# Attention scores over 32 rows of packed keys, and expert products in plain float32

## The chip, the cores and the metric

The kernel runs on one core of a Trainium2 chip. The core has TensorE (matrix products into PSUM), VectorE, ScalarE and GpSimd, and SyncE, which here only issues DMAs. The metric is the device time of one execution in microseconds, the median of the runs.

## What is computed

Input x has 8 batches of 512 rows with 128 features. The layer norm xn goes two ways, and the results are multiplied and added to x.

```
q, k, v = xn @ Wq, xn @ Wk, xn @ Wv            # 16 query heads of 8, 8 key heads of 8
probs   = softmax(q4 @ k4.T / sqrt(8))         # per batch and head: 512 x 512
a_dot   = probs @ v4
a_mem   = (elu(q) @ memory) / (elu(q) @ memory_norm)
s       = a_dot * (1 - w) + a_mem * w
top 2 of 8 experts a row, softmax of the two logits
expert  = gelu(xn @ w1[e].T + b1[e]) @ w2[e].T + b2[e]      # 128 -> 512 -> 128
out     = x + s * silu(mixed experts)
```

## The kernel before, in words

**Attention.** The work is cut into 32 units (8 batches x 4 groups of 4 query heads). A unit needs 16 tiles of 128x512 scores twice. Once queries lie on the partitions: `scores` (L916-926) writes a tile to bank 0 or 1 and VectorE's `maxima` (L732-740) reduces it to the negated row maximum. Once keys lie on the partitions, with the maximum as two more rows of the product: `probabilities` (L901-914) writes to bank 4 or 5 and ScalarE's `exps` (L555-563) takes the exponential. `sums` (L928-938) multiplies four exponentiated tiles with the values; its four products write 32 partitions each. The operands are float32r, split into a high and a low part: head j's query rows (24 of data, 2 of maxima) lie at partitions 32j of `q_stack`. Its keys lie at the same rows of `k_zero[:, pair, j, :]`, whose other 96 rows are zero, so that each product runs over 128 rows and only those of head j count. Tile n of a unit is query block n // 4 and head n % 4, in both uses.

**Steps.** `unit_loop` runs 34 steps. In step st the maxima of unit st are finished (tiles 4 to 15), the probabilities and sums of unit st-1 are made, the output of unit st-2 is turned by four transposes (`output`, L1001-1009), and the first four maxima tiles of unit st+1 are made. Every engine has its own program in this order, and waits on counters. TensorE's order is written out in `step` (L940-1120): for c = 0 to 3 come probability, score, probability, then an insertion, probability, score, probability, score, and often `sums`; behind c = 3 come hidden matmuls and the first scores of the next unit. A probability waits for the exponential two tiles back, a score for the maximum two tiles back.

**Experts.** Rows are scattered by GpSimd into slots sorted by expert; 20 blocks of 512 slots (two halves of 256, each with an expert) are worked off in steps 4 to 23, with the end of a block in the step behind. In step st SyncE loads weights, biases and rows of the next block (`load_block`, L331-342). The weights go to one buffer `w_raw`; GpSimd splits them into `w_hi` and `w_lo` (L458-473), and the next load waits for that (`w_split`). TensorE turns the rows (four transposes to bank 2, L1072), ScalarE copies them to `x_hi` and VectorE subtracts to `x_lo` (L787). `hidden(f)` (L944-956), f = 0 to 3, makes for each half three float32r products over 256 slots: hi x hi, hi x lo, lo x hi. ScalarE applies GELU (L598), VectorE casts to `h_hi` (L801), VectorE or GpSimd subtracts to `h_lo` (L804, L476). `result(n, f)` (L958-975) again makes three products for each half, with the weights stationary, so y comes out with features on the partitions in bank 2; `result(n, 0)` ends step st, the others stand in c = 0 of the next. ScalarE adds b2 (L582), four transposes turn y to bank 3 (L1077), and VectorE multiplies with the gate into `y_rows` (L782), which SyncE stores. In a step SyncE's queue has the y store, then the block load, then the two DMAs that put the maxima (`m_hi`, `m_lo`) into `q_stack` (L386).

**The end.** When all blocks are stored, GpSimd gathers each row's two expert results (L487, 64 indirect DMAs) while units 25 to 31 run. Step 31 of ScalarE waits for them and applies SiLU (L609).

Of the kernel before, what the change touches and what calls it, by code (L numbers as in the profile page):

```python
# [62 lines left out]
POOL_TILES = (1, 3)  # L63
# [56 lines left out]

def max_bank(u, n):

    return n % 4 if u == 0 else n % 2


def build(nc, x, wq, wk, wv_router, mem_block, mem_weight, w_experts, b_experts, consts_in, out):
    ctx = ExitStack()
    with ctx:
# [3 lines left out]
        def sem(name):  # L132
# [46 lines left out]
        k_zero = sb("k_zero", [P, 2, 4, SEQ], F32R)  # L179
# [9 lines left out]
        scratch = sb("scratch", [P, 6152])  # L189
        w_raw = scratch[:, 0:2048].rearrange("p (h w) -> p h w", h=2)  # L190
        x_rows = scratch[:, 2048:2048 + 2 * 4 * XW].rearrange("p (b q d) -> p b q d", b=2, q=4)
        h_f32 = scratch[:, 3080:3080 + 2048].rearrange("p (b s) -> p b s", b=4)
        y_sb = scratch[:, 5128:5128 + BS]
        y_rows = scratch[:, 5640:5640 + BS].rearrange("p (q d) -> p q d", q=4)
        bias = sb("bias", [P, 2, 2, FT + 1])
        w_hi = sb("w_hi", [P, 2, 2 * FF], F32R)
        w_lo = sb("w_lo", [P, 2, 2 * FF], F32R)
        x_hi = sb("x_hi", [P, BS], F32R)
        x_lo = sb("x_lo", [P, BS], F32R)
        h_hi = sb("h_hi", [P, FT, BS], F32R)  # L200
        h_lo = sb("h_lo", [P, FT, BS], F32R)
# [56 lines left out]
        w_hi_ready, w_split = sem("w_hi_ready"), sem("w_split")  # L258
        xt_psum, x_hi_ready, x_lo_ready = sem("xt_psum"), sem("x_hi_ready"), sem("x_lo_ready")
        h_psum, h_ready, h_hi_ready, h_lo_ready, h_lo_pool = (  # L260
            sem(k) for k in ("h_psum", "h_ready", "h_hi_ready", "h_lo_ready", "h_lo_pool"))
        y_psum, y_copied, yt_psum, yt_ready, y_stored = (
            sem(k) for k in ("y_psum", "y_copied", "yt_psum", "yt_ready", "y_stored"))
# [10 lines left out]
        BLOCK_IN = 5 * 16  # L274
# [5 lines left out]
        def _(sp):  # L280
# [38 lines left out]
            def load_keys(sp_pair, pair):  # L319

                for j in range(4):
                    for row, n in ((0, HL), (HL, DH)):
                        sp.dma_start(k_zero[32 * j + row:32 * j + row + n, sp_pair % 2, j, :].bitcast(F32),
                                     k_rows[bass.ds(pair * 4 + j, 1), 0:n].rearrange("a r s -> (a r) s"))\
                          .then_inc(k_in[sp_pair % 2], 16)
# [5 lines left out]
            def load_block(st, n, experts):  # L331
                for h, e in enumerate(experts):
                    sp.dma_start(w_raw[:, h], w_experts[bass.ds(e, 1)].rearrange("a p w -> p (a w)"))\
                      .then_inc(block_in[(st - FIRST_BLOCK) % 2], 16)
                    sp.dma_start(bias[:, (st - FIRST_BLOCK) % 2, h, :],
                                 b_experts[bass.ds(e, 1)].rearrange("a p w -> p (a w)")).then_inc(block_in[(st - FIRST_BLOCK) % 2], 16)
# [7 lines left out]
            def step(st, t, batch, half):  # L344
# [15 lines left out]
                def block():  # L360


                    if has_block(st - FIRST_BLOCK + 1):
# [6 lines left out]
                        else:  # L370
                            sp.wait_ge(w_split, n * 2)
# [25 lines left out]
            def store_and_start(st, b, half):  # L397
                if st == 6:

                    sp.wait_ge(zeros_stored, 16 * (BLOCKS + 1))  # L400
                    sp.wait_ge(ones_set, 4)
# [19 lines left out]
        def _(pool):  # L421
# [3 lines left out]
            pool.memset(k_zero[:].bitcast(F32), 0.0).then_inc(setup, 1)  # L425
# [32 lines left out]
            def step(st, t, batch, half):  # L458
                if has_block(st - FIRST_BLOCK):
                    n = t - FIRST_BLOCK  # L460

                    pool.wait_ge(block_in[(st - FIRST_BLOCK) % 2], half(2 - FIRST_BLOCK) * BLOCK_IN)
                    for k, w in enumerate((slice(0, FF), slice(FF, 2 * FF))):
                        if st > FIRST_BLOCK:
                            if k == 0:
                                pool.wait_ge(h_psum, n * FT)
                            else:
                                pool.wait_ge(y_psum, n)
                        pool.tensor_tensor(w_hi[:, :, w], w_raw[:, :, w], ones[:, 0:1].unsqueeze(2).to_broadcast([P, 2, FF]),  # L469
                                           ALU.mult).then_inc(w_hi_ready, 1)  # L470
                        pool.wait_ge(w_hi_ready, n * 2 + (k + 1))
                        pool.tensor_tensor(w_lo[:, :, w], w_raw[:, :, w], w_hi[:, :, w].bitcast(F32), ALU.subtract)\  # L472
                            .then_inc(w_split, 1)
                    for f in POOL_TILES:
                        pool.wait_ge(h_hi_ready, n * 4 + (f + 1))
                        pool.tensor_tensor(h_lo[:, f, :], h_f32[:, f, :], h_hi[:, f, :].bitcast(F32),  # L476
                                           ALU.subtract).then_inc(h_lo_pool, 1)

# [29 lines left out]
        def _(act):  # L508
# [56 lines left out]
            def step(st, t, batch, half):  # L565
                a_on, o_on = has_unit(st - 1), has_unit(st - 2)
                n = t - FIRST_BLOCK
                for c in range(4):
# [7 lines left out]
                    if c == 1 and has_block(st - FIRST_BLOCK - 1):  # L576
                        act.wait_ge(y_psum, n)
                        if st - FIRST_BLOCK - 1 >= 1:
                            act.wait_ge(yt_psum, n - 1)
                        for h in range(2):  # L580
                            r = slice(HS * h, HS * (h + 1))
                            ins = A.activation(y_sb[:, r], ps[:, 2, r], ACT.Identity,  # L582
                                               bias=bias[:, (st - FIRST_BLOCK - 1) % 2, h, FT:FT + 1])
                        ins.then_inc(y_copied, 1)
                    if c == 2 and has_block(st - FIRST_BLOCK):
                        act.wait_ge(xt_psum, n + 1)
                        if st > FIRST_BLOCK:
                            act.wait_ge(y_psum, n)
# [27 lines left out]
        def _(dve):  # L616
# [115 lines left out]
            def maxima(st, t, ns):  # L732

                for n in ns:
                    c, j = n // 4, n % 4
# [6 lines left out]
            def step(st, t, batch, half):  # L742
# [12 lines left out]
                for c in range(4):  # L755
# [22 lines left out]
                    if c == 2 and has_block(st - FIRST_BLOCK - 1):  # L778
                        dve.wait_ge(yt_psum, n)
                        if st - FIRST_BLOCK - 1 >= 1:  # L780
                            dve.wait_ge(y_stored, (n - 1) * 16)
                        V.tensor_tensor(y_rows, ps[:, 3, :].rearrange("p (q d) -> p q d", q=4),  # L782
                                        x_rows[:, (st - FIRST_BLOCK - 1) % 2, :, DM:XW].to_broadcast([P, 4, DM]), ALU.mult)\
                         .then_inc(yt_ready, 1)
                    if c == 3 and has_block(st - FIRST_BLOCK):
                        dve.wait_ge(x_hi_ready, n + 1)
                        V.tensor_tensor(x_lo[:], ps[:, 2, :], x_hi[:].bitcast(F32), ALU.subtract).then_inc(x_lo_ready, 1)  # L787
# [10 lines left out]
                def hidden(f):  # L798

                    dve.wait_ge(h_ready, n * 4 + (f + 1))  # L800
                    V.tensor_copy(h_hi[:, f, :], h_f32[:, f, :]).then_inc(h_hi_ready, 1)  # L801
                    if f not in POOL_TILES:
                        dve.wait_ge(h_hi_ready, n * 4 + (f + 1))
                        V.tensor_tensor(h_lo[:, f, :], h_f32[:, f, :], h_hi[:, f, :].bitcast(F32),  # L804
                                        ALU.subtract).then_inc(h_lo_ready, 1)
# [375 lines left out]
```

## Time and profile before

| | |
|---|---|
| three runs | 699.42, 700.61, 700.88 us |
| median | 700.61 us |
| span of the profiled execution | 699.5 us |
| busy: TensorE, VectorE, ScalarE, GpSimd | 621.1, 552.3, 476.9, 385.4 us |
| chain that ended last | TensorE 57%, VectorE 14%, GpSimd 12%, issue 6%, DMA 5% |
| DMA | 70.0 MB, 100 GB/s |

For the profiled execution no time is given beside its span, from the first to the last instruction; the span stands for it. The records of TensorE's matmuls overlap, since a matmul's record includes the way through the array, so the sum of records is more than the time, and the start-to-start distance is the time that a matmul takes from the others. The chain of waits goes back from the last instruction to what released each; there pieces have no overlap.

### The profile page before, as it was taken

The page shows a single profiled execution, that of the slowest core. Times are in us where ns is not written, and L with a number is a line of the kernel's source. Part 1 is how long each engine was busy: PE and PEld are TensorE (multiplying, and loading weights), DVE is VectorE, ACT ScalarE, POOL GpSimd, SP SyncE. Part 2 cuts the span into 40 slices and gives each one's busy share as a digit, 9 for nine tenths or more (in the row PEclk, how much of TensorE's full clock was granted, in tenths as well). Part 3 has the DMA queues.
Part 4 walks back from the last instruction along what each step waited for, and adds up shares of the span by engine and source line. Part 5 has one row for each costly group of instructions (what it writes and reads, how often), then busy time and mean ns, then how long its engine had stood idle before and what let it go on. Part 6 is the DMA issues. An engine that isn't in the chain of part 4 may idle for free.

```text
span 699.5 us, 12292 instructions
## 1 busy us (share of the span) xinstructions
PE 621.1 (89%) x3524; PEld 376.5 (54%) x3524; DVE 552.3 (79%) x1114; ACT 476.9 (68%) x930; POOL 385.4 (55%) x284
## 2 busy tenths in 40 slices
PE   0846589997999999999999999999999999999945
PEld 0723344445666666666666666666666644444412
DVE  5686688765888888888888888888888878888816
ACT  4625316664878788877878887787888756666664
POOL 4427757535355664445566444556654427778840
PEclk9969859998999999999999999999999999999987
DMA  8927642223373133433323333332333012234213
GB/s 245 238 59 217 172 139 69 63 90 100 113 211 92 56 95 101 116 104 97 90 57 94 99 115 104 97 95 63 93 92 116 29 38 77 77 51 60 36 23 120
DMA packets 59371, 70.02 MB, mean 100 GB/s; under 512 B 14528, under 2 KB 43456, under 8 KB 59328
## 3 DMA queue, kind: packets, MB, share of 16 engines
q1 hardware_dynamic: 51648, 61.07, 30.5%
q0 software_dynamic: 7680, 8.43, 5.7%
q8 instruction: 20, 0.33, 0.2%
q14 instruction: 23, 0.19, 0.1%
HBM read 45.28 MB, written 23.67 MB: 99 GB/s over the span
## 4 chain that ended last, share of the span: by engine, by line
PE 57%; DVE 14%; POOL 12%; issue 6%; DMA 5%; SPq 3%; ACT 1%; DVEq 0%; POOLq 0%; ACTq 0%
PE ps L925 13%; PE ps L913 11%; POOL xs L487 11%; PE ps L937 10%; DVE neg_max L739 5%; PE ps L953 3%; PE ps L971 3%; PE ps L972 3%; PE ps L973 3%; PE ps L954 3%; PE ps L955 3%; DMA k_rows<-k_split 2%; DVE att L777 1%; PE ps L1077 1%; PE ps L1072 1%
## 5 line engine op out<-in xcount | busy, mean ns | idle before, releaser
L739 DVE TENSOR_REDUCE neg_max<-ps 128x1 f32<-128x512 f32 x512 | 333.5, 684 | 74.2 <-PE ps L925 73.6
L563 ACT ACTIVATE probs<-ps 128x512 f32<-128x512 f32 x512 | 277.6, 604 | 151.6 <-PE ps L913 150.7
L925 PE MATMUL ps<-k_zero,q_stack 128*128 128x512 f32 x512 | 218.0, 439 | 11.8 <-DVE neg_max L739 9.5
L913 PE MATMUL ps<-q_stack,k_zero 128*128 128x512 f32 x512 | 209.6, 429 | 15.5 <-ACT probs L563 10.3
L476 POOL TENSOR_TENSOR h_lo<-scratch,h_hi 128x512 fp32r<-128x512 f32 x40 | 51.7, 1292 | 175.5 <-DVE h_hi L801 175.5
L913 PEld LDWEIGHTS ps<-q_stack,k_zero 128*128 128x128 f32 x512 | 97.9, 192 | 91.3 <-ACT probs L563 73.1
L925 PEld LDWEIGHTS ps<-k_zero,q_stack 128*128 128x128 f32 x512 | 98.9, 195 | 76.5 <-DVE neg_max L739 60.6
L937 PE MATMUL ps<-probs,v_pair 128*32 128x512 f32 x1024 | 136.9, 607 | 0.7 <-ACT probs L563 0.7
L472 POOL TENSOR_TENSOR w_lo<-scratch,w_hi 128x1024 fp32r<-128x1024 f32 x40 | 95.5, 2387 | 3.1
L487 POOL DMA_INDIRECT xs<-y_slots,slots x64 | 80.1, 1252 | 20.5 <-issue 18.8
L469 POOL TENSOR_TENSOR w_hi<-scratch,consts 128x1024 fp32r<-128x1024 f32 x40 | 76.7, 1918 | 21.5 <-DMA scratch<-x_slots 18.6
L598 ACT ACTIVATE scratch<-ps,bias 128x256 f32<-128x256 f32 x160 | 64.5, 470 | 15.8 <-PE ps L955 13.7
L455 POOL DMA_INDIRECT x_slots<-xn,slots x64 | 62.9, 983 | 19.8 <-issue 18.9
L801 DVE CAST h_hi<-scratch 128x512 fp32r<-128x512 f32 x80 | 47.5, 594 | 0.0
L953 PE MATMUL ps<-x_hi,w_hi 128*128 128x256 f32 x160 | 47.0, 294 | 0.0
L971 PE MATMUL ps<-h_hi,w_hi 128*128 128x256 f32 x160 | 46.7, 292 | 0.0
L972 PE MATMUL ps<-h_lo,w_hi 128*128 128x256 f32 x160 | 45.7, 286 | 0.0
L973 PE MATMUL ps<-h_hi,w_lo 128*128 128x256 f32 x160 | 45.6, 285 | 0.0
L954 PE MATMUL ps<-x_lo,w_hi 128*128 128x256 f32 x160 | 45.0, 281 | 0.0
L955 PE MATMUL ps<-x_hi,w_lo 128*128 128x256 f32 x160 | 44.9, 281 | 0.0
L937 PEld LDWEIGHTS ps<-probs,v_pair 128*32 128x32 f32 x1024 | 20.2, 108 | 42.6 <-issue 31.5
L953 PEld LDWEIGHTS ps<-x_hi,w_hi 128*128 128x128 f32 x160 | 30.1, 188 | 17.7 <-ACT scratch L598 16.8
(113 smaller groups left out, 692.6 us busy)
## 6 DMA issues: line engine op xcount, KB each, us to landing
scratch<-in_w_experts SPq DMA_DIRECT2D x40, 512.0 KB, 3.6
x_slots<-q_stack SPq DMA_DIRECT2D x20, 258.0 KB, 7.4
scratch<-x_slots SPq DMA_DIRECT2D x20, 258.0 KB, 4.5
y_slots<-scratch SPq DMA_DIRECT2D x20, 256.0 KB, 2.2
q_stack<-q_rows SPq DMA_DIRECT2D x128, 36.0 KB
q_rows<-q_split SPq DMA_DIRECT2D x16, 256.0 KB
xs<-in_x SPq DMA_DIRECT2D x8, 256.0 KB, 5.0
k_rows<-k_split SPq DMA_DIRECT2D x16, 128.0 KB
```

Of the source, the lines that this page charges most:

```text
L469: pool.tensor_tensor(w_hi[:, :, w], w_raw[:, :, w], ones[:, 0:1].unsqueeze(2).to_broadcast([P, 2, FF]), ALU.mult).then_inc(w_hi_ready, 1)
L472: pool.tensor_tensor(w_lo[:, :, w], w_raw[:, :, w], w_hi[:, :, w].bitcast(F32), ALU.subtract)\
L487: pool.indirect_dma_start(out=xs[:, t, :], out_offset=None, in_=y_slots, in_offset=bass.IndirectOffsetOnAxis(ap=slots[:, k, t:t + 1], axis=0),
L563: A.activation(probs[:, n % 8, :], ps[:, score_bank(st, n), :], ACT.Exp, scale=SCALE).then_inc(p_ready, 1)
L739: V.tensor_reduce(neg_max[:, st % 2, 4 * j + c:4 * j + c + 1], ps[:, max_bank(st, n), :], AX.X, ALU.max, negate=True).then_inc(max_ready, 1)
L913: T.matmul(ps[:, score_bank(st, n), :], k_zero[:, (st // 2) % 2, j, P * c:P * (c + 1)], q_stack[:, st % 4, :], start=True, stop=True).then ...
L925: T.matmul(ps[:, max_bank(st, n), :], q_stack[:, st % 4, P * c:P * (c + 1)], k_zero[:, (st // 2) % 2, j, :], start=True, stop=True).then_i ...
L937: ins = T.matmul(ps[32 * j:32 * j + 32, 6, :], v_pair[:, (st // 2) % 2, c, VW * j:VW * j + 32], probs[:, 4 * (c % 2) + j, :], start=(c == ...
L953: T.matmul(ps[:, 2 + f % 2, r], w_hi[:, h, w], x_hi[:, r], start=True, stop=False)
L971: T.matmul(ps[:, 2, r], w_hi[:, h, w], h_hi[:, f, r], start=(f == 0 and h == 0), stop=False)
L972: T.matmul(ps[:, 2, r], w_hi[:, h, w], h_lo[:, f, r], start=False, stop=False)
L973: ins = T.matmul(ps[:, 2, r], w_lo[:, h, w], h_hi[:, f, r], start=False, stop=(f == FT - 1 and h == 1))
```

## The change

There are two parts. (1) `k_zero` becomes `k_rot`, one set of keys with head j at rows 32j to 32j+31 (the DMAs write the same rows without the index j); score products in both uses take only those 32 rows of keys and queries. For the maxima the order of the 16 tiles is changed by a table, `MAX_J`. (2) Weights, rows and hidden values of the experts are used unsplit in float32. The weights are loaded into two buffers in turn. The result product has the hidden values stationary, so y comes out with slots on the partitions, and b2 is added by a product of ones with a row. Rows are turned into bank 3, y is read by VectorE from bank 2. The splits, subtractions, the y transposes and the b2 activation are gone.

```diff
+MAX_J = (2, 2, 3, 3, 2, 0, 1, 3, 1, 0, 2, 0, 1, 3, 1, 0)
+def max_tile(n):
+    j = MAX_J[n]
+    return MAX_J[:n].count(j), j
...
 def load_block(st, n, experts):
-                    sp.dma_start(w_raw[:, h], w_experts[bass.ds(e, 1)].rearrange("a p w -> p (a w)"))\
+                    sp.dma_start(w_of[(st - FIRST_BLOCK) % 2][:, h], w_experts[bass.ds(e, 1)].rearrange("a p w -> p (a w)"))\
...
+                    sp.dma_start(b2_row[0:1, (st - FIRST_BLOCK) % 2, h, :], b2_experts[bass.ds(e, 1)])\
+                      .then_inc(block_in[(st - FIRST_BLOCK) % 2], 16)
...
                         if st == FIRST_BLOCK - 1:
                             sp.wait_ge(mem_used, BATCH)
-                        else:
-                            sp.wait_ge(w_split, n * 2)
+                            sp.wait_ge(setup, 5)
+                        elif st > FIRST_BLOCK:
+                            sp.wait_ge(y_psum, n - 1)
...
 GpSimd, ScalarE (start)
-            pool.memset(k_zero[:].bitcast(F32), 0.0).then_inc(setup, 1)
+            pool.memset(k_rot[:].bitcast(F32), 0.0).then_inc(setup, 1)
+            pool.memset(b2_row[:], 0.0).then_inc(setup, 1)
-            for j in range(4):
-                r = slice(32 * j, 32 * j + 32)
-                A.activation(k_zero[r, :, j, :], k_zero[r, :, j, :].bitcast(F32), ACT.Identity, bias=k_one[r])\
-                    .then_inc(ones_set, 1)
+            A.activation(k_rot[:], k_rot[:].bitcast(F32), ACT.Identity, bias=k_one).then_inc(ones_set, 1)
...
 ScalarE step
-                            ins = A.activation(y_sb[:, r], ps[:, 2, r], ACT.Identity,
-                                               bias=bias[:, (st - FIRST_BLOCK - 1) % 2, h, FT:FT + 1])
...
-                        A.copy(x_hi[:], ps[:, 2, :]).then_inc(x_hi_ready, 1)
+                        A.copy(x_cols[:], ps[:, 3, :]).then_inc(x_cols_ready, 1)
...
+                    if st > FIRST_BLOCK:
+                        act.wait_ge(y_psum, n)
...
 VectorE step
-                        V.tensor_tensor(x_lo[:], ps[:, 2, :], x_hi[:].bitcast(F32), ALU.subtract).then_inc(x_lo_ready, 1)
...
-                    maxima(st + 1, t + 1, (0, 1))
...
-                    hidden(0)
-                    hidden(1)
...
+                    maxima(st + 1, t + 1, range(4))
...
 TensorE probabilities, scores
-                    T.matmul(ps[:, score_bank(st, n), :], k_zero[:, (st // 2) % 2, j, P * c:P * (c + 1)],
-                             q_stack[:, st % 4, :], start=True, stop=True).then_inc(st_psum, 1)
+                    T.matmul(ps[:, score_bank(st, n), :], k_rot[32 * j:32 * j + 32, (st // 2) % 2, P * c:P * (c + 1)],
+                             q_stack[32 * j:32 * j + 32, st % 4, :], start=True, stop=True).then_inc(st_psum, 1)
...
-                    T.matmul(ps[:, max_bank(st, n), :], q_stack[:, st % 4, P * c:P * (c + 1)],
-                             k_zero[:, (st // 2) % 2, j, :], start=True, stop=True).then_inc(s_psum, 1)
+                    T.matmul(ps[:, max_bank(st, n), :], q_stack[32 * j:32 * j + 32, st % 4, P * c:P * (c + 1)],
+                             k_rot[32 * j:32 * j + 32, (st // 2) % 2, :], start=True, stop=True).then_inc(s_psum, 1)
...
 TensorE hidden, result
-                        T.matmul(ps[:, 2 + f % 2, r], w_hi[:, h, w], x_hi[:, r], start=True, stop=False)
-                        T.matmul(ps[:, 2 + f % 2, r], w_hi[:, h, w], x_lo[:, r], start=False, stop=False)
-                        ins = T.matmul(ps[:, 2 + f % 2, r], w_lo[:, h, w], x_hi[:, r], start=False, stop=True)
+                        ins = T.matmul(ps[:, 2 + f % 2, r], w_of[(st - FIRST_BLOCK) % 2][:, h, w], x_cols[:, r], start=True, stop=True)
...
+                    if f == 0:
+                        for h in range(2):
+                            T.matmul(ps[:, 2, HS * h:HS * (h + 1)], ones, b2_row[:, par, h, :].unsqueeze(1).to_broadcast([P, 2, DM]),
+                                     start=(h == 0), stop=False)
+                    for q in range(4):
+                        r = slice(P * q, P * (q + 1))
+                        ins = T.matmul(ps[:, 2, r], h_f32[:, f, r], w_of[par][:, q // 2, w], start=False,
+                                       stop=(f == FT - 1 and q == 3))
...
 TensorE step, c == 2 and behind c == 3
                         if st > FIRST_BLOCK:
-                            pe.wait_ge(y_copied, n)
+                            pe.wait_ge(h_ready, n * 4)
...
-                    if c == 2 and y_on:
-                        pe.wait_ge(y_copied, n)
-                        for q in range(4):
-                            ins = T.transpose(ps[:, 3, P * q:P * (q + 1)], y_sb[:, P * q:P * (q + 1)], ident)
-                        ins.then_inc(yt_psum, 1)
...
-                    pe.wait_ge(w_split, n * 2 + 1)
-                    pe.wait_ge(x_lo_ready, n + 1)
+                    pe.wait_ge(x_cols_ready, n + 1)
```

## Rows read from the trace of the kernel before

**Rows 1.** The page: busy time of TensorE and the others; granted clock in 40 slices.
```profile
PE 621.1 (89%) x3524; PEld 376.5 (54%) x3524; DVE 552.3 (79%) x1114; ACT 476.9 (68%) x930; POOL 385.4 (55%) x284
...
PEclk9969859998999999999999999999999999999987
```

**Rows 2.** The page: the chain that ended last, by engine and by line.
```profile
PE 57%; DVE 14%; POOL 12%; issue 6%; DMA 5%; SPq 3%; ACT 1%; DVEq 0%; POOLq 0%; ACTq 0%
PE ps L925 13%; PE ps L913 11%; POOL xs L487 11%; PE ps L937 10%; DVE neg_max L739 5%; PE ps L953 3%; PE ps L971 3%; PE ps L972 3%; PE ps L973 3%; PE ps L954 3%; PE ps L955 3%; DMA k_rows<-k_split 2%; DVE att L777 1%; PE ps L1077 1%; PE ps L1072 1%
```

**Rows 3.** Waits, 300 to 500 us: us in total, times, longest.
```profile
ACT probs L563 <- PE ps L913: 31.9, 49, 1.1
...
DVE neg_max L739 <- PE ps L925: 19.0, 40, 0.7
...
PE ps L925 <- DVE neg_max L739: 3.3, 8, 0.5
```

**Rows 4.** TensorE in order of time: start us, us.
```profile
352.64 0.40 PE L913 MATMUL ps<-q_stack,k_zero 128*128 128x512 f32 x1
...
356.40 0.40 PE L913 MATMUL ps<-q_stack,k_zero 128*128 128x512 f32 x1
...
366.79 0.28 PE L953 MATMUL ps<-x_hi,w_hi 128*128 128x256 f32 x1
```

**Rows 5.** Pieces of the chain: start us, us.
```profile
220.38 0.99 PE ps L937 x8
...
340.89 0.44 PE ps L1072 x4
...
342.46 0.23 PE ps L925
342.69 1.00 PE ps L937 x8
343.69 0.43 PE ps L913
...
346.70 0.12 PE ps L953
...
546.26 0.99 PE ps L937 x8
```

**Rows 6.** TensorE in order of time, before the units.
```profile
68.09 1.16 PE L896 MATMUL ps<-memb,scratch 128*128 128x130 f32 x8 [1.42 <-DVE scratch L726]
69.09 1.02 PE L879 MATMUL ps<-xnT,wqp 128*128 128x512 f32 x2
```

**Rows 7.** Groups of instructions, whole span: busy us, mean ns; then idle before.
```profile
L937 PE MATMUL ps<-probs,v_pair 128*32 128x512 f32 x1024 | 136.9, 607 | 0.7 <-ACT probs L563 0.7
```

**Rows 8.** VectorE in order of time.
```profile
346.27 1.29 DVE L739 TENSOR_REDUCE neg_max<-ps 128x1 f32<-128x512 f32 x2 [0.60 <-PE ps L925]
...
357.74 0.26 DVE L769 RECIPROCAL rden<-ps 128x16 f32<-128x16 f32 x1
...
359.68 1.97 DVE L739 TENSOR_REDUCE neg_max<-ps 128x1 f32<-128x512 f32 x3
362.15 0.69 DVE L782 TENSOR_TENSOR scratch<-ps,scratch 128x512 f32<-128x512 f32 x1 [0.51 <-PE ps L1077]
362.76 1.28 DVE L739 TENSOR_REDUCE neg_max<-ps 128x1 f32<-128x512 f32 x2
```

**Rows 9.** ScalarE in order of time.
```profile
348.55 1.55 ACT L598 ACTIVATE scratch<-ps,bias 128x256 f32<-128x256 f32 x4
```

**Rows 10.** Busy by stretch: length, PE, PEld, DVE, ACT, POOL; clock, DMA, GB/s.
```profile
119.00:133.00 14.00, 13.82 (x72) 6.46 (x71) 11.64 (x22) 8.82 (x19) 10.65 (x12) 1.00 0.28 76
167.00:174.00 7.00, 6.83 (x26) 6.15 (x27) 2.08 (x3) 2.86 (x5) 4.08 (x2) 0.54 0.13 32
```

**Rows 11.** Waits, 141 to 184 us, then 572 to 676 us.
```profile
PE ps L913 <- DMA q_stack<-m_lo: 5.1, 1, 5.1
...
ACT xs L609 <- DMA xs<-y_slots,slots: 4.3, 1, 4.3
```

More of the change, by code:

```diff
@@ L187, in build @@
         o_tmp = sb("o_tmp", [P, TPB, 4, DH])
-        scratch = sb("scratch", [P, 6152])
-        w_raw = scratch[:, 0:2048].rearrange("p (h w) -> p h w", h=2)
+        scratch = sb("scratch", [P, 5640])
+        w_even = scratch[:, 0:2048].rearrange("p (h w) -> p h w", h=2)
+        w_odd = sb("w_odd", [P, 2, 2 * FF])
+        w_of = (w_even, w_odd)
         x_rows = scratch[:, 2048:2048 + 2 * 4 * XW].rearrange("p (b q d) -> p b q d", b=2, q=4)
         h_f32 = scratch[:, 3080:3080 + 2048].rearrange("p (b s) -> p b s", b=4)
[L193 to L201, printed above, removed]
+        y_rows = scratch[:, 5128:5128 + BS].rearrange("p (q d) -> p q d", q=4)
+        bias = sb("bias", [P, 2, 2, FT])
+        b2_row = sb("b2_row", [P, 2, 2, DM])
+        x_cols = sb("x_cols", [P, BS])
         q_neg, q_exp, q_tanh, sigma = (
@@ L257, in build @@
         block_in = [sem("block_in0"), sem("block_in1")]
[L258 to L263, printed above, removed]
+        xt_psum, x_cols_ready = sem("xt_psum"), sem("x_cols_ready")
+        h_psum, h_ready = sem("h_psum"), sem("h_ready")
+        y_psum, yt_ready, y_stored = sem("y_psum"), sem("yt_ready"), sem("y_stored")
         gathered = [sem("gathered0"), sem("gathered1")]
@@ L458, in step @@
             def step(st, t, batch, half):
[L459 to L477, printed above, removed]
                 if st % 2 == 0 and has_unit(st + 2):
@@ L796, in step @@
                     return
[L798 to L805, printed above, removed]
                 if has_unit(st):
@@ L809, in step @@
                 if b_on:
-                    maxima(st + 1, t + 1, (0, 1))
-                if f_on:
-                    if st > FIRST_BLOCK:
-                        dve.wait_ge(y_psum, n)
-                    hidden(0)
-                    hidden(1)
-                if b_on:
-                    maxima(st + 1, t + 1, (2,))
-                if f_on:
-                    hidden(2)
-                    hidden(3)
-                if b_on:
-                    maxima(st + 1, t + 1, (3,))
+                    maxima(st + 1, t + 1, range(4))
             def finish(b):
@@ L952, in hidden, with result @@
                         r = slice(HS * h, HS * (h + 1))
-                        T.matmul(ps[:, 2 + f % 2, r], w_hi[:, h, w], x_hi[:, r], start=True, stop=False)
-                        T.matmul(ps[:, 2 + f % 2, r], w_hi[:, h, w], x_lo[:, r], start=False, stop=False)
-                        ins = T.matmul(ps[:, 2 + f % 2, r], w_lo[:, h, w], x_hi[:, r], start=False, stop=True)
+                        ins = T.matmul(ps[:, 2 + f % 2, r], w_of[(st - FIRST_BLOCK) % 2][:, h, w], x_cols[:, r], start=True, stop=True)
                     ins.then_inc(h_psum, 1)
-                def result(n, f):
-                    if f in POOL_TILES:
-                        k = len(POOL_TILES)
-                        pe.wait_ge(h_lo_pool, n * k + (POOL_TILES.index(f) + 1))
-                    else:
-                        k = FT - len(POOL_TILES)
-                        pe.wait_ge(h_lo_ready, n * k + (f - sum(g < f for g in POOL_TILES) + 1))
-                    w = slice(FF + P * f, FF + P * (f + 1))
-                    for h in range(2):
-                        r = slice(HS * h, HS * (h + 1))
-                        T.matmul(ps[:, 2, r], w_hi[:, h, w], h_hi[:, f, r], start=(f == 0 and h == 0), stop=False)
-                        T.matmul(ps[:, 2, r], w_hi[:, h, w], h_lo[:, f, r], start=False, stop=False)
-                        ins = T.matmul(ps[:, 2, r], w_lo[:, h, w], h_hi[:, f, r], start=False,
-                                       stop=(f == FT - 1 and h == 1))
+                def result(n, par, f):
+                    pe.wait_ge(h_ready, n * 4 + (f + 1))
+                    w = slice(FF + P * f, FF + P * (f + 1))
+                    if f == 0:
[6 more added lines that the diff above has]
+                                       stop=(f == FT - 1 and q == 3))
                     if f == FT - 1:
@@ L1061, in step @@
                     if c == 0 and y_on:
-                        result(n - 1, 1)
-                        result(n - 1, 2)
+                        result(n - 1, (st - FIRST_BLOCK - 1) % 2, 1)
+                        result(n - 1, (st - FIRST_BLOCK - 1) % 2, 2)
                     if c == 1 and o_on:
@@ L1085, in step @@
                     if c == 0 and y_on:
-                        result(n - 1, 3)
+                        result(n - 1, (st - FIRST_BLOCK - 1) % 2, 3)
                     if a_on and 1 <= c < 3:
@@ L1118, in step @@
                     pe.wait_ge(h_ready, n * 4 + 3)
-                    pe.wait_ge(w_split, n * 2 + 2)
-                    result(n, 0)
+                    result(n, (st - FIRST_BLOCK) % 2, 0)
             pe.wait_ge(mem_used, BATCH)
```

41 lines of the change are left out of this document (14 added, 27 removed).

## Prediction

> **What bounds the kernel now.** I read the totals first: TensorE is busy for 89% of the span, VectorE for 79%, and the granted clock is full through the middle [rows 1]. The page's chain gives 57% of the span to TensorE and 11% to the gathers of GpSimd [rows 2]. The reader should not stop at the 89%, because a matmul's record is longer than the time it holds the array; so the waits come next. Between 300 and 500 us (ten steps) TensorE's matmuls wait 3.3 us for VectorE, while ScalarE's exponentials wait 31.9 us and VectorE's maxima 19.0 us for TensorE [rows 3]. So in the 20 steps that carry an expert block, TensorE sets the pace. The same sums stand at 220.38 and, 16 steps on, at 546.26 [rows 5]: a step is 20.37 us. In one of them the first probability score stands at 352.64, the second group of four (c = 1) at 356.40 and the first hidden matmul at 366.79 [rows 4]. I call the parts A0 (c = 0, with results 1 to 3: 3.76 us), A1 (c = 1 to 3: 10.39 us) and B (hidden matmuls, four scores, turn, sums, result 0: 20.37 - 3.76 - 10.39 = 6.22 us).
>
> Two other stretches are paced differently. Steps 1 to 3 have no block and take 14 us each, with VectorE busy for 11.6 us of it [rows 10]. After the last block 64 gathers run on GpSimd, and ScalarE stands 4.3 us waiting for their last transfer [rows 11]; whatever the attention units do there, the end follows the last block at a fixed distance unless a step grows by 4.3/7 = 0.6 us.
>
> **Prices.** The chain pieces show spacing rather than latency. A 512-column score takes 0.23 us, a 256-column expert matmul 0.12 [rows 5]. A plain float32 matmul is two passes here: sums has 1,024 records for 32 units of 16 products [rows 7]. Eight passes of 128x130 columns start at 68.09 and the next group at 69.09, 0.125 us each; but the first of a series pays for its weights; four transposes of 128 columns take 0.44, 0.11 each [rows 5, 6]. I take 0.11 for a 128-column pass, with 0.125 as the other end. Sums' two passes of 512 columns hold 1.00 us with their entry, so a 256-column pass lies between half of 0.43 (two cycles a column at 2.4 GHz) and 0.25; I take 0.22.
>
> **Experts on TensorE.** Now: 48 matmuls x 0.12 = 5.7 us a step. After: 8 hidden matmuls x 2 x 0.22 = 3.5; 16 result matmuls x 2 x 0.11 = 3.5; 2 bias matmuls x 2 x 0.22 = 0.9; together 7.9, that is 2.2 more. The four transposes of y go (-0.44). By part: the hiddens add 3.5 - 2.9 = 0.6 and result 0 with its bias adds 1.75 - 0.7 = 1.05 to B; results 1 to 3 add 2.64 - 2.14 = 0.5 to A0.
>
> **Scores.** Each reads 32 rows of its own, so neighbours lie in different row groups, and the new table keeps neighbours different. Nothing in this trace has row groups in use. The nearest row is sums, whose four products lie in four column groups: eight passes in 1.00 us where one after another they would need 8 x 0.43. So at the good end a visit of three or four ready scores costs one 0.23, at the bad end 0.23 each. I take the good end.
>
> **Changing layout.** Sums also shows what the change into another layout costs. Its pieces take 1.00 us, and the score behind it 0.43 instead of 0.23: 1.20 us [rows 5] for 0.86 us of columns (2 x 0.43). A visit thus costs about 0.3 us beyond its columns, half of it at each end. Before there are 4 visits a step. After, the scores are a third layout, and following the order of the calls in step I count 14 borders in A0 and A1 and 12 in and behind B: 26 instead of 8. The bounds are 0 (only column groups cost it) and 0.15 for each border. I take 0.14, next to the row, so a visit of packed scores costs 0.23 + 0.28 = 0.5 us. The Trainium skill, "TensorEngine Tiling (Array Packing)", Key Properties, says that changing the tiling mode, not merely the tile, drains TensorE; sums in this trace agrees (0.3 us a visit), and no row here shows it for row groups. By that rule the upper price holds, without it the zero.
>
> **The parts after, at these prices.**
> - A0: packed visit 0.5, results 1 and 2 1.76, packed visit 0.5, result 3 0.88: 3.65 us (-0.1). ScalarE's four exponentials (0.49 apart) and one copy fit beside it, as they do now.
> - A1: six packed visits 3.0, two groups of transposes 0.9, three sums at 0.95 (their borders are in part those of the scores beside them) 2.85: 6.8 us of TensorE, so it is no longer the bound. What is late next is VectorE: two maxima back to back stand 0.60 apart [rows 8], nine are 5.4; the output's division and add occupy it from 357.74 to 359.68, 1.9; y_rows, by the next start, 0.6: 7.9 us [rows 8]. The removed x_lo (0.6) is not among them. Both engines interleave in a fixed order: VectorE cannot start the maxima of c = 2 before 3.1 us, TensorE's tenth score waits for that until 3.7, and following the order from there with 0.45 us for a score to arrive I get 8.35 us (-2.0).
> - B: hiddens 3.5, four lone scores at 0.5 each 2.0, turn 0.2, sums 1.15, result 0 1.75: 8.6 us (+2.4). Here every score stands alone between full-array matmuls, so it pays two borders and overlaps with nothing. VectorE, rid of six casts and subtractions, idles; ScalarE (eight GELUs about 0.36 apart, 2.9 us [rows 9], and two table loads) has the same work as before in a part that is longer, and is covered.
> A step: 3.65 + 8.35 + 8.6 = 20.6 us, +0.3, and over 20 steps **+6 us**.
>
> **Once only.** At the first block SyncE's queue waits for GpSimd's split of the weights ahead of the DMAs for the maxima rows, so TensorE stands 5.1 us for m_lo [rows 11]; then it runs mostly at the 1.2 GHz level (granted 0.54 over 167 to 174) through 6.8 busy us [rows 10]. After it, that wait is gone, the second weight buffer is loaded at the start of the step and the rows go out as soon as they are ready: -5.1 and, half of 6.8, -3.4. **-8.5 us.** In steps 1 to 3 sums alternates with scores already, so no borders are added but two around the transposes, while packing takes some 2 us off TensorE; VectorE's 11.6 of 14 leaves room for 0.8 us: **-2.5 us**. Memset and bias activation at the start get smaller but stand beside the load and statistics of x: 0. GpSimd's split hid beside TensorE everywhere else: 0. Two small DMAs for the b2 rows a block: SyncE issues them after the y store of c = 2 and ahead of the maxima rows, which become ready only in B, half a step of A1 later: 0. If the rows were late, the first probability score of the next step would wait, with everything behind it on TensorE. The end: 0, for lack of anything but gathers there.
>
> Sum: 699.5 - 8.5 - 2.5 + 6 = 694.5 us of span. The profiled execution is known by its span of 699.5 us, which lies 1.1 us under the median of the three runs, 700.6, so **696 us**.
>
> **Rivals.**
> 1. Borders between full array and row groups are free, only packing counts. A0: 0.23 + 1.76 + 0.23 + 0.88 = 3.1; A1 about 8.1 by VectorE; B 8.6 less 8 borders of 0.14 = 7.5; a step of 18.7, -1.7 x 20 = -34, and the once-only -11: **656 us**. For it: four transposes between scores cost 0.44 and hardly a border. Against it: they share the full layout with the scores beside them, sums does not.
> 2. Slower: packed scores don't overlap, since each waits on a semaphore of its own and the weights of the next score have to be loaded in the same layout. Then the seven scores of A0 cost 1.6 instead of 0.5 beside the borders (4.8), A1 is TensorE's again (21 x 0.23, transposes 0.9, sums 2.7, eleven borders 1.6: 10.1) and B stays at 8.6: 23.5 a step, +3.1 x 20 = +63, - 8.5: **755 us**. It decides from the point where A1 comes over about 8.65 us: there the step's loss, 20 times, has used up the 11 us gained once. With overlap of pairs only, half of it: A1 9.3, A0 4.0, 21.9 a step, **723 us**. For it: in A1 the two probabilities of a visit wait for exponentials half a microsecond apart, so they are often not ready together. The same skill's "TensorE: Matmul & The Clock Gate", Part 3, gives 3.07x measured for four row groups, which speaks against it; no run here shows it yet.
> 3. The clock: with 32 of 128 rows at work and VectorE pacing A1, the granted clock may fall to its lower level in the block steps as it did after the stall. At half rate the 7.9 us of expert columns alone double: over 800 us. Nothing in the trace has so few rows at work for long.
>
> **How the numbers follow.** Forecast 0.43, and its own range 684 to 712; rival 1 and prices between it and the forecast 0.25; rival 2 0.27, with most of it at pairs; rival 3 0.05. A change of 0.2% (1.4 us) is what a measurement can tell. Of the forecast's mass 0.25 lies below 699.2, 0.07 within and 0.11 above; so faster 0.50, same 0.07, slower 0.43. The range leaves out the lower part of rival 1, the far end of rival 2 and rival 3: 662 to 732.
>
> **What would show it.** Scores of different row groups starting under 0.02 us apart, and six such visits in A1; if they start 0.23 apart, rival 2. A hidden matmul after a lone score beginning some 0.4 us behind the score's start rather than 0.23: the border; if 0.23, rival 1. B near 8.6 us and A1 near 8.4, with more waits of TensorE for VectorE there. No 5 us gap and no slow clock at the first block. A B shorter than 7.5 or an A1 longer than 9.5 would make the prediction wrong even if the total happens to fit.

## The result

The changed kernel takes 788.44 us (median of 4 runs, 786.93 to 789.33) where the kernel before took 700.18; the ratio is 1.126 (95% interval 1.1245 to 1.1279). Forecast were 696 us and a range of 662 to 732: wrong in sign and far outside. The profiled execution has a span of 784.8 us, 85.3 more than before.

First the page after, which answers to [rows 1] and [rows 2]. The row to stop at is the granted clock: 5 to 6 tenths from the fifth slice to the ninth, and 5 in the last nine.

```profile
PE 712.8 (91%) x3524; PEld 349.1 (44%) x3524; DVE 457.7 (58%) x974; ACT 467.1 (60%) x887; POOL 161.3 (21%) x165
...
PEclk9969655569999999999999999999999555555555
...
PE 82%; DVE 8%; ACT 4%; DMA 2%; issue 1%; SPq 1%; DVEq 0%; ACTq 0%
```

Those slices are the steps without a block (and, in the fifth, the stretch just ahead of them). Busy time by stretch (columns as in [rows 10]): two stretches without blocks, two with.

```profile
119.00:135.00 16.00, 15.29 (x55) 5.34 (x54) 9.26 (x16) 6.50 (x12) 12.04 (x14) 0.50 0.20 63
181.00:188.00 7.00, 7.00 (x41) 5.24 (x40) 2.08 (x3) 4.73 (x9) 0.23 (x1) 1.00 0.24 59
300.00:340.00 40.00, 39.66 (x233) 22.52 (x230) 21.85 (x38) 28.85 (x56) 0.31 (x1) 1.00 0.33 96
640.00:680.00 40.00, 37.87 (x133) 12.16 (x126) 21.73 (x38) 17.21 (x33) 29.93 (x24) 0.50 0.30 55
```

Before, the stretch from 119 to 133 had the clock at 1.00 and 13.82 of 14 us busy [rows 10]. After, TensorE is nearly as busy (15.29 of 16) but at the 1.2 GHz level, and VectorE and ScalarE wait for it. I took the start of the first probability of each unit from both traces and subtracted:

| stretch | before | after | difference |
|---|---|---|---|
| up to unit 0 | 100.6 | 101.9 | +1.3 |
| units 0 to 3 (no block) | 42.4 | 61.8 | +19.3 |
| units 3 to 5 (first block) | 46.5 | 43.3 | -3.2 |
| units 5 to 23 (18 block steps) | 366.5 | 388.5 | +22.0 |
| unit 23 to 24 | 18.2 | 17.1 | -1.1 |
| units 24 to 31 (no block) | 96.5 | 145.9 | +49.4 |
| behind that | 28.7 | 26.4 | -2.3 |

So 68.7 of the 85.3 us arise where no expert is computed: a step of 14.0 us became one of 21.2. The gathers, which paced the end before [rows 11], are done some 42 us before ScalarE comes to need them: the last one is issued at 712.35 and takes 3.3 to 3.8 us to land, the first SiLU starts at 758.01, without a wait for a DMA.

The block steps came out near the forecast's size: 21.6 us on average where 20.6 had been laid out. Here is TensorE in order of time in one of them. L863 is a probability score, L875 a maxima score, L916 a result product, L887 sums, L903 hidden, L931 the turn of the maxima; `w_odd` and `scratch` are the two weight buffers.

```profile
336.49 0.50 PE L863 MATMUL ps<-q_stack,k_rot 32*128 32x512 f32 x1
336.49 0.50 PE L875 MATMUL ps<-k_rot,q_stack 32*128 32x512 f32 x1
336.49 0.49 PE L863 MATMUL ps<-q_stack,k_rot 32*128 32x512 f32 x1
336.92 2.05 PE L916 MATMUL ps<-w_odd,scratch 128*128 128x128 f32 x16
338.90 0.50 PE L863 MATMUL ps<-q_stack,k_rot 32*128 32x512 f32 x1
...
341.61 0.50 PE L863 MATMUL ps<-q_stack,k_rot 32*128 32x512 f32 x1
341.70 0.49 PE L875 MATMUL ps<-k_rot,q_stack 32*128 32x512 f32 x1
342.10 0.50 PE L863 MATMUL ps<-q_stack,k_rot 32*128 32x512 f32 x1
342.19 0.48 PE L875 MATMUL ps<-k_rot,q_stack 32*128 32x512 f32 x1
342.60 1.07 PE L887 MATMUL ps<-probs,v_pair 128*32 128x512 f32 x8
...
349.09 1.13 PE L903 MATMUL ps<-x_cols,scratch 128*128 128x256 f32 x4
350.15 0.50 PE L875 MATMUL ps<-k_rot,q_stack 32*128 32x512 f32 x1
350.57 0.28 PE L931 MATMUL ps<-consts,neg_max 128*16 128x128 f32 x1
350.78 0.50 PE L875 MATMUL ps<-k_rot,q_stack 32*128 32x512 f32 x1
351.21 0.48 PE L903 MATMUL ps<-x_cols,scratch 128*128 128x256 f32 x1
```

Three packed scores start within 0.01 us, so they overlap. The matmul behind them starts 0.43 us later, where one pass of columns needs 0.21: about 0.2 is the border. The four passes of one `hidden` (two halves, two passes each) last from 349.09 to the next score at 350.15, 1.06 us, that is 4 x 0.216 and again 0.2. A score alone costs 0.43 where the kernel before paid 0.23. And a visit can fall apart: at 341.61 only two scores are ready, the next two come 0.49 us later, and the visit lasts 0.99 us instead of 0.43.

### The profile page after: what moved, and what is told of

The parts are those of the page before. It is cut to its first block, busy times and chain, and to the rows that moved or that the text cites. A ratio compares the mean times of both kernels' runs of the same rounds, so it can differ in the third digit from the quotient of the medians.

```text
span 784.8 us, 11940 instructions
## 1 busy us (share of the span) xinstructions
PE 712.8 (91%) x3524; PEld 349.1 (44%) x3524; DVE 457.7 (58%) x974; ACT 467.1 (60%) x887; POOL 161.3 (21%) x165
## 4 chain that ended last, share of the span: by engine, by line
PE 82%; DVE 8%; ACT 4%; DMA 2%; issue 1%; SPq 1%; DVEq 0%; ACTq 0%
PE ps L887 21%; PE ps L863 17%; PE ps L875 15%; PE ps L903 11%; PE ps L916 10%; DVE neg_max L713 4%; PE ps L951 3%; PE ps L912 3%; ACT probs L546 2%; DMA k_rows<-k_split 2%; PE ps L819 1%; PE ps L931 1%; PE ps L808 1%; DMA xs<-in_x 1%; DVE top_i L631 1%
## 5 line engine op out<-in xcount | busy, mean ns | idle before, releaser
L875 PE MATMUL ps<-k_rot,q_stack 32*128 32x512 f32 x512 | 255.5, 593 | 10.9 <-DVE neg_max L713 9.6
L863 PE MATMUL ps<-q_stack,k_rot 32*128 32x512 f32 x512 | 198.9, 574 | 10.4 <-ACT probs L546 9.7
L887 PE MATMUL ps<-probs,v_pair 128*32 128x512 f32 x1024 | 174.9, 764 | 0.7 <-ACT probs L546 0.7
L875 PEld LDWEIGHTS ps<-k_rot,q_stack 32*128 32x128 f32 x512 | 99.2, 219 | 130.3 <-DVE neg_max L713 65.0
L863 PEld LDWEIGHTS ps<-q_stack,k_rot 32*128 32x128 f32 x512 | 81.6, 224 | 107.3 <-ACT probs L546 88.4
L461 POOL DMA_INDIRECT x_slots<-xn,slots x64 | 63.0, 984 | 19.8 <-issue 18.9
L903 PE MATMUL ps<-x_cols,scratch 128*128 128x256 f32 x160 | 45.2, 405 | 0.0
L903 PE MATMUL ps<-x_cols,w_odd 128*128 128x256 f32 x160 | 45.2, 405 | 0.0
L887 PEld LDWEIGHTS ps<-probs,v_pair 128*32 128x32 f32 x1024 | 22.3, 119 | 50.2 <-issue 41.6
L916 PE MATMUL ps<-w_odd,scratch 128*128 128x128 f32 x320 | 42.6, 281 | 0.0
L916 PE MATMUL ps<-scratch 128*128 128x128 f32 x320 | 42.6, 281 | 0.0
L916 PEld LDWEIGHTS ps<-w_odd,scratch 128*128 128x128 f32 x320 | 38.8, 191 | 5.4 <-issue 4.9
L916 PEld LDWEIGHTS ps<-scratch 128*128 128x128 f32 x320 | 38.8, 191 | 5.4 <-issue 4.9
L903 PEld LDWEIGHTS ps<-x_cols,w_odd 128*128 128x128 f32 x160 | 27.1, 189 | 17.8 <-ACT scratch L572 8.4
L903 PEld LDWEIGHTS ps<-x_cols,scratch 128*128 128x128 f32 x160 | 27.1, 189 | 17.8 <-ACT scratch L572 8.4
```

What stands on the lines that cost most here:

```text
L461: pool.indirect_dma_start(out=x_slots, out_offset=bass.IndirectOffsetOnAxis(ap=slots[:, k, t:t + 1], axis=0), in_=xn[:, t, :], in_offset=N ...
L863: T.matmul(ps[:, score_bank(st, n), :], k_rot[32 * j:32 * j + 32, (st // 2) % 2, P * c:P * (c + 1)], q_stack[32 * j:32 * j + 32, st % 4, : ...
L875: T.matmul(ps[:, max_bank(st, n), :], q_stack[32 * j:32 * j + 32, st % 4, P * c:P * (c + 1)], k_rot[32 * j:32 * j + 32, (st // 2) % 2, :], ...
L887: ins = T.matmul(ps[32 * j:32 * j + 32, 6, :], v_pair[:, (st // 2) % 2, c, VW * j:VW * j + 32], probs[:, 4 * (c % 2) + j, :], start=(c == ...
L903: ins = T.matmul(ps[:, 2 + f % 2, r], w_of[(st - FIRST_BLOCK) % 2][:, h, w], x_cols[:, r], start=True, stop=True)
L916: ins = T.matmul(ps[:, 2, r], h_f32[:, f, r], w_of[par][:, q // 2, w], start=False, stop=(f == FT - 1 and q == 3))
```

## Experiments

In all of them but the one that issues each score twice, keys lie in the zero-padded tile again, so that rows can be chosen: `rows_of` gives 128, 64 or 32 rows by where the score stands. "Idle" means the steps without a block, "lone" the four scores among the hidden matmuls.

```diff
+def rows_of(step, lone, j):
+    k = IDLE_ROWS if no_block(step) else LONE_ROWS if lone else BLOCK_ROWS
+    return slice(32 * j // k * k, 32 * j // k * k + k)
...
-                    T.matmul(ps[:, score_bank(st, n), :], k_zero[:, (st // 2) % 2, j, P * c:P * (c + 1)],
-                             q_stack[:, st % 4, :], start=True, stop=True).then_inc(st_psum, 1)
+                    r = rows_of(st + 1, False, j)
+                    T.matmul(ps[:, score_bank(st, n), :], k_zero[r, (st // 2) % 2, j, P * c:P * (c + 1)],
+                             q_stack[r, st % 4, :], start=True, stop=True).then_inc(st_psum, 1)
```

The parts A0, A1 and B below are means over 15 steps, measured between the same instructions as in the prediction. Each ratio is to the kernel before, measured beside the run.

**Scores alone.** Kernel before, new tile order, with

```diff
+IDLE_ROWS, LONE_ROWS, BLOCK_ROWS = 32, 32, 32
```

> The kernel before with packed scores alone: every score product reads its own 32 rows (of the zero-padded keys), tiles in the new order; experts stay split. Theory (the time was lost because the granted clock falls to half in the steps without a block once scores use 32 rows): the steps without a block take about 21.2 us as in the changed kernel, +69 us; a block step is shorter than 20.37 us, A0 3.5, A1 9.2, B 7.4 = 20.1; the stall at the first block stays: 699.5 + 69 - 5 = 763 us. Rival (the clock falls because the work moved off TensorE with the experts, or from both parts together): full clock in the steps without a block, about 694 us.

Measured: 748.2 us, ratio 1.066 (1.063 to 1.069). Idle steps 21.2 us, the clock at half in them; block steps 19.63 (A0 3.55, A1 8.63, B 7.45) against 20.37. The scores' part alone brings the slow clock. The expected 763 was too high by 15. In the spans, the 20 block steps are 12 us shorter than expected (20.1 a step had been expected; the difference is nearly all in A1), and the step that ends the last block and the stretch behind unit 31 together 3.5 us shorter than before.

**Experts alone.** The changed kernel with 128, 128, 128 and the old order of tiles.

> The changed kernel with its expert part alone: scores run over 128 rows of zero-padded keys in the old order. Theory: full clock in the steps without a block (14.0 us each); block steps longer by the dearer expert products, 8 hidden and 2 bias matmuls at 2 x 0.216, 16 results at 2 x 0.11, less the four y transposes: 20.4 + 1.7 = 22.1 us; the stall at the first block gone: 699.5 + 34 - 5.5 = 728 us. Rival (VectorE, freed of casts, lets scores come earlier and hides part of it): 21 us a step, 707 us. If the clock falls here too, the rows of the scores are not the cause: over 770 us.

Measured: 714.0 us, ratio 1.017 (1.014 to 1.020); clock full; idle steps 14.0; block steps 21.29 (A0 4.29, A1 9.64, B 7.36). The rival's size was the better one: A1 lost 0.8 us, of which the transposes of y are 0.44; where the rest went was not traced. The first block step has no stall (units 3 to 5: 41.5 us instead of 46.5).

**128 rows where there is no block.** The changed kernel with 128, 32, 32.

> The changed kernel, but in the steps without a block the scores run over 128 rows of zero-padded keys; in the block steps they stay packed. Theory (rows at work keep the clock): clock full in those steps, 14 us each instead of 21.2, block steps as in the changed kernel at 21.7: 784.8 - 69 = 716 us. Rival (the clock depends on how long TensorE is occupied, and the packed order made it idle; the padded scores occupy it again, so also about 716) is not told apart here; rival (clock follows something else, such as the experts' absence): still about 785 us.

Measured: 719.8 us, ratio 1.026 (1.022 to 1.030): 68.7 us less than the changed kernel, with nothing else altered. Idle steps 13.97 us, the clock at 1.00 in nearly all of them. Packed scores alone bring the slow clock, 128 rows in the idle steps take it away: this shows the main cause.

**64 rows there.** The changed kernel with 64, 32, 32.

> The changed kernel, but in the steps without a block the scores run over the 64 rows that hold their head (the other 32 are zero). Theory: what counts is how much of the array is at work. If 64 rows suffice for the full clock, about 716 us as with 128 rows; if not, half clock in these steps, 21 us or more each, 785 us. A result between would show a clock that changes within these steps.

Measured: 731.5 us (727.9 to 738.7), between; the trace is of the slowest, 738.7. Behind the last block, idle steps take 14.1 to 14.5 us where the clock is full (from 606.8 to 644.4 us) and 20.6 to 20.7 where it is at half (644.4 to 681.9 but for 3.4 us). The instructions of these steps are the same; what differs is the clock. At half clock 64 rows take hardly less than 32 (20.6 against 21.2), at full clock hardly more than 128 (14.1 against 14.0). So it is the clock that makes the long steps.

**Each packed score twice.** The changed kernel, and in the steps without a block

```diff
-                    T.matmul(ps[:, max_bank(st, n), :], q_stack[32 * j:32 * j + 32, st % 4, P * c:P * (c + 1)],
-                             k_rot[32 * j:32 * j + 32, (st // 2) % 2, :], start=True, stop=True).then_inc(s_psum, 1)
+                    for k in range(2 if no_block(st - 1 if n < 4 else st) else 1):
+                        ins = T.matmul(ps[:, max_bank(st, n), :], q_stack[32 * j:32 * j + 32, st % 4, P * c:P * (c + 1)],
+                                       k_rot[32 * j:32 * j + 32, (st // 2) % 2, :], start=True, stop=True)
+                    ins.then_inc(s_psum, 1)
```

and the same for the probabilities.

> The changed kernel, but in the steps without a block each packed score is issued twice in a row (same operands, same place in PSUM; the second counts). Theory (the clock follows how many rows are at work for how long): twice the time on 32 rows is like once on 64, so the clock moves between its levels in those steps, as it did with 64 rows. Rival (what counts is the time for which TensorE streams anything): full clock in those steps. Rival (any product over 32 rows counts for nothing): half clock throughout, and those steps longer still, up to 21.2 + 32 x 0.43 = 35 us.

Measured: 830.6 us (one run). Busy by stretch from 640 to 680 us, for 128 rows, 64 rows, 32 rows (scores alone) and 32 rows twice, one fence each:

```profile
640.00:680.00 40.00, 39.46 (x199) 17.83 (x197) 32.95 (x62) 24.41 (x49) 33.44 (x24) 1.00 0.33 47
```

```profile
640.00:680.00 40.00, 38.85 (x138) 14.87 (x138) 23.41 (x43) 18.15 (x34) 33.44 (x24) 0.60 0.35 52
```

```profile
640.00:680.00 40.00, 38.23 (x136) 12.67 (x135) 21.41 (x39) 16.45 (x31) 29.71 (x21) 0.50 0.32 44
```

```profile
640.00:680.00 40.00, 39.96 (x157) 18.55 (x155) 19.18 (x34) 14.82 (x27) 20.23 (x21) 0.54 0.20 48
```

The second number is TensorE's busy time, the third from the end the granted clock. With each score twice TensorE is busy for 39.96 of 40 us, more than in any of the others, and has the full clock for hardly any of it. So it is not the time TensorE is busy. The theory, rows times time, is neither shown nor refuted. The clock did move: in this run it was full from 139.2 to 152.9 us, among the steps ahead of the first block, and from 675.1 to 678.5, where the run with each packed score once had half throughout. But it moved less than with 64 rows. And the runs are not equal in rate: a step with the scores twice lasts 26.6 us at half clock, one with 64 rows 14.1 or 20.7, so that the same rows times columns are spread over more time. What the four rows show is an order by the rows that one product uses; rows times columns per microsecond would give the same order, and no run separates the two.

**Packed only where a block keeps the clock.** Kernel before, new tile order, with 128, 32, 32.

> The kernel before (split experts), scores packed to 32 rows in the block steps only; over 128 rows in the steps without a block. Theory: full clock throughout, steps without a block 14.0 us, block steps 19.6 us as in the run with packed scores alone: 700 - 20 x 0.74 = 686 us. Rival (the packed scores of the block steps only look good, because the stretch behind them was slow and is what was counted): about 700 us.

Measured: 686.5 us, ratio 0.979 (0.975 to 0.983), 0.5 us from the expected; a block step mostly 19.4 to 19.8 us (one of 22.6, and the first 23.9).

**Lone scores over 128 rows, split experts.** Kernel before with 128, 128, 32.

> As the run before it, and besides the four lone scores among the hidden matmuls (the first tiles of the next unit) run over 128 rows too; packed are only the scores that stand in groups. Theory (a packed score alone between full-array matmuls pays a border at each end and overlaps with nothing): the part from the first hidden matmul to the next step falls from 7.45 back to 6.1 us, a block step from 19.6 to 18.3, in all 700 - 41 = 659 us. Rival (VectorE or ScalarE, busy 16 us and more of a step in a fixed order, is next): 18.9 us a step or more, 671 us.

Measured: 682.7 us, ratio 0.972 (0.967 to 0.978), 24 us above the expected. Of 1.3 us a step only some 0.2 came: B 7.02 instead of 7.47, and A1 0.2 longer. That is on the rival's side, but neither of its engines is what comes next. The chain of waits from 340 to 362 us names what is next: the DMA that brings the maxima rows, and its two pieces in that stretch.

```profile
by line: DMA q_stack<-m_lo 38.4%; PE ps L932 21.6%; PE ps L957 13.6%; PE ps L991 5.0%; PE ps L992 3.3%; PE ps L993 3.2%; SPq L404 2.8%; PE ps L945 2.7%; PE ps L1028 2.7%; PE ps L1092 2.7%; PE ps L1097 2.0%; PE ps L973 2.0%; DVE m_hi L769 1.
...
339.70 4.44 DMA q_stack<-m_lo
...
359.18 4.02 DMA q_stack<-m_lo
```

**Lone scores over 128 rows, plain experts.** The changed kernel with 128, 128, 32.

> The changed kernel with scores over 128 rows in the steps without a block and for the lone scores; packed in groups only. Theory: the last part of a block step falls from 9.10 to 7.36 us (as in the run with the experts alone), a step from 21.6 to 19.9, in all 720 - 34 = 685 us. Rival (the part is long because of the plain float32 products, not because of borders): it stays above 8.5 us and the whole above 708.

Measured: 690.9 us, ratio 0.985 (0.982 to 0.989). B falls from 9.10 to 7.65 us: eight borders are worth 1.45, or 0.18 each. That is 0.3 us less than the theory had, which is the 6 us by which the whole lies above the expected 685. With its plain experts this kernel is 8 us slower than the one with split experts and the same scores (682.7), as experts alone cost 13 us against the kernel before: the second part of the change lost time in both pairs.

**Maxima rows first at the first block.** As the run with lone scores on split experts, with

```diff
-                if no_block(st):
+                if no_block(st) or st == FIRST_BLOCK:
```

ahead of `maxima_rows()`, `block()` in SyncE's step.

> As the run with full-row lone scores on split experts, and in the first block step SyncE issues the maxima rows before it loads the next block. Theory: the 5 us wait of TensorE at the start of the second block step goes and nothing else, 5.4 us less than that run; the forecast had put 8.5 us on it (wait and slow clock behind it). Rival (the load of the second block, now issued later, is late for GpSimd's split and gives the time back): no change.

Measured: 681.7 us against 682.7: no difference outside the spread. The first gap went (units 3 to 4: 18.5 us instead of 23.7) and came back in the next step (23.3 instead of 19.7): the time is the rival's. The wait is not the one that it named, though. GpSimd's split of the late weights ends at 178.92; SyncE's next load waits for that, the maxima rows stand behind this load, and TensorE is idle for 4.1 us until they land at 186.71. The same wait had moved on by one step.

**Maxima rows always first.**

```diff
-                if no_block(st):
-                    maxima_rows()
-                    block()
-                else:
-                    block()
-                    maxima_rows()
+                maxima_rows()
+                block()
```

> As the run with full-row lone scores on split experts, and in every block step SyncE issues the maxima rows ahead of the next block's load. Theory (in that run each step now ends on the maxima rows, whose DMA takes 4.4 us beside the megabyte of weights and stands in 38% of the chain between 340 and 362 us): with the rows ahead of the weights a block step falls from 19.6 to 18.3 us and the stall at the first block goes: 683 - 20 x 1.3 - 5 = 652 us. Rival (the weights then arrive too late for GpSimd's split, and hidden 0 waits for it): 19.5 us a step or more, 680 us.

Measured: 663.3 us, ratio 0.946 (0.943 to 0.948), faster than both kernels, 11 us above the expected. A block step is 18.71 us where 18.3 had been expected (A0 3.80, A1 8.63, B 6.28), and the stall at the first block is gone for good (18.4 and 18.7 us). In the chain of the same stretch the DMA is no longer there:

```profile
by line: PE ps L928 28.9%; PE ps L953 22.6%; PE ps L987 6.9%; PE ps L941 6.7%; PE ps L969 6.1%; PE ps L1088 5.3%; PE ps L988 4.3%; PE ps L970 4.3%; PE ps L989 4.3%; PE ps L971 4.3%; PE ps L1093 4.0%; ACT probs L577 2.8%; PE ps L1004 0.9%; i
```

## Why the prediction was wrong

**The step that failed is the once-only sum for the steps without a block** ("-2.5 us" for steps 1 to 3, and "The end: 0, for lack of anything but gathers there"). Both took the full clock for granted. By the clock's records in the trace it stays at its lower level from 82 us until the first block is under way at 171 and falls again when the last block ends at 611; the kernel before had it slow from 81 to 105 and, at the first block, from 166.6 to 173.4. That is +19.3 and +49.4 us, and restoring 128 rows there takes 68.7 us off. Rival 3 named the mechanism and set it in the wrong place: the block steps, with full-array expert products among the scores, have the clock at 1.00, while in the idle steps, whose TensorE work is almost all scores and sums, it is at 0.50. The rival was priced only in the block steps and got 0.05. The mechanism could not be read from the trace before; that the idle steps consist of scores could.

**The end.** The bound of 0.6 us a step within which the gathers hide attention fits what came, and the growth was 7.2: 50 us in seven steps, of which 4.3 at most went into ScalarE's old wait.

**Steps 1 to 3.** No run shows the -2.5 us. The slow clock covered it, and where the run with 64 rows had the full clock its idle steps behind the last block took 14.1 us at best, against 14.0 with 128 rows; 32 rows were never seen there at full clock for a whole step.

**Layout borders.** The choice of the upper price was right in kind: lone scores cost more packed than unpacked (B +1.37 on split experts, +1.74 on plain ones). The term was too small, 0.14 for a border where 0.17 to 0.22 was measured (1.37, 1.45 and 1.74 over eight borders). The prediction's own row says more than was taken from it: 1.20 - 0.86 = 0.34 us a visit, half of which is 0.17; rounding it to 0.3 put the upper bound at 0.15. The rule of the Trainium skill, "TensorEngine Tiling (Array Packing)", Key Properties (a change of the tiling mode drains TensorE), fits these 0.35 to 0.4 us a visit beyond the columns.

**Overlap of scores.** Right: ready scores start 0.00 to 0.01 us apart, and rival 2 at its full price falls.

**A1.** Right in size (8.59 for 8.35 forecast) by luck, for the forecast had VectorE setting the pace there and TensorE with 6.8 us of work. Waits after, from 300 to 500 us (us in total, times, longest; PEld is the weight load ahead of a product):

```profile
DVE neg_max L713 <- PE ps L875: 74.6, 74, 2.1
...
PEld ps L863 <- ACT probs L546: 34.4, 67, 0.8
...
PEld ps L875 <- DVE neg_max L713: 6.0, 18, 0.3
```

It is VectorE that waits for TensorE, and the forecast sign, more waits of TensorE for VectorE, is absent. In the step shown TensorE has work from 340.43 to 349.09 but for 0.16 us. Three of the six visits fell apart into two pairs, because a probability waits for the exponential two tiles back, which is what rival 2 had said for its case of pairs; the visits together take 4.2 us, not 3.0, and the two groups of transposes with their borders 1.3, not 0.9. VectorE's path, read as the bound, hid that TensorE's sum was nearly 2 us short.

**Expert products.** 0.216 for a 256-column pass (0.22 taken), 0.112 for 128 columns (0.11). Right. Alone they cost 0.9 us a step instead of 1.7: A0 grew by the 0.5 forecast, B by 1.28 instead of 1.65, and A1 shrank by 0.8 instead of 0.44.

**The block step** was 21.3 to 21.7 us, 21.6 on average, for 20.6 forecast: A0 +0.3, A1 +0.24, B +0.5. B's part is its borders (12 x 0.04 = 0.5); that borders account for the rest is argued only. (The forecast's 20.6 - 20.37 is 0.23, so 20 steps of it are 4.6 us and not 6.)

**The first block.** -8.5 forecast (5.1 for the wait, 3.4 for the slow clock behind it). Units 3 to 5 took 46.5 us before. With the experts alone, at full clock and without the wait, they took 41.5, with block steps 0.9 us dearer; so wait and slow clock were worth about 46.5 - 41.5 + 2 x 0.9 = 6.8 us, and the part of the clock is about 1.7, half of what was put down for it. After, they took 43.3, against 42.5 in the run with 128 rows in the idle steps: another 0.8 us was lost, as the clock is still slow when the first block begins.

## What to carry to other kernels

Packing products into fewer rows saves columns but can cost the clock: before packing, mark the stretches in which little but the packed products runs, try the zero-padded form there, and read the granted clock of both (here 14.0 us a step at 1.00 against 21.2 at 0.50). A packed product pays where it stands with neighbours of other row groups, and loses where it stands alone between full-array work; choose by position. And a step shortened on its main engine brings forward the next wait, here a small DMA queued behind a large one, which is settled by the order of two calls.

## What was not expected of the hardware

The granted clock fell to half (0.50) with TensorE busy for 38 of 40 us, and stayed at 0.54 with it busy for 39.96 of 40, while products over 128 rows of which 96 were zeros kept it at 1.00. So neither occupation nor non-zero data ordered these runs; the rows addressed by a product did (128: 1.00; 64: 0.60; 32: 0.50 between 640 and 680 us), and so would rows times columns per microsecond. Whether the overlap of row groups has a part in it was not tried.
